# Head mixing of a talking-heads attention block: from 120-row blocks over the whole array to 60-row blocks on quarter tiles, with raw scores per head sent through DRAM

**Profiler page.** The page is one execution under the profiler, slowest core; times in us unless marked ns, Lnnn a source line. Parts: engine busy times, 40 slices in busy tenths (PEclk is TensorE's granted clock), DMA queues, the critical chain, the costliest instruction groups (busy, mean ns, idle before and its releaser), DMA issues. The chain is left out here.

```text
span 2559.4 us, 61856 instructions
## 1 busy us (share of the span) xinstructions
PE 2488.2 (97%) x20864; PEld 2355.1 (92%) x20864; DVE 1787.0 (70%) x5534; ACT 1123.2 (44%) x3855; POOL 794.0 (31%) x1760
## 2 busy tenths in 40 slices
PE   8699999999999999999999997899999999999998
PEld 8599999999999999999999997799999999999997
DVE  4577777777777777777777775767676767676763
ACT  3255555555555555555555555333333333333331
POOL 2355445454555455544555453000000000000000
PEclk9799999999999999999999998999999999999998
DMA  5012000000000000000000000101010101011100
GB/s 166 13 40 61 16 18 17 15 16 18 17 14 16 18 18 14 18 16 18 15 16 16 18 17 25 25 21 33 21 32 21 32 21 33 22 31 26 27 21 18
DMA packets 83075, 65.22 MB, mean 25 GB/s; under 512 B 7882, under 2 KB 82586, under 8 KB 82978
## 3 DMA queue, kind: packets, MB, share of 16 engines
q1 hardware_dynamic: 81922, 63.06, 8.9%
q0 software_dynamic: 1056, 1.07, 0.2%
HBM read 46.06 MB, written 18.04 MB: 25 GB/s over the span
## 5 line engine op out<-in xcount | busy, mean ns | idle before, releaser
L489 ACT ACTIVATE at_ex<-at_bank,at_shift 120x165 f32<-120x165 f32 x1088 | 417.6, 392 | 223.2 <-POOL at_shift L423 221.4
L658 PE MATMUL at_bank<-co_kron,at_ex 121*83 121x120 f32 (+1 forms) x4352 | 509.2, 266 | 0.0
L646 PE MATMUL at_bank<-at_kt,at_qg 128*120 128x166 f32 x2176 | 493.6, 308 | 5.0 <-DVE at_qg_r L615 4.9
L647 PE MATMUL at_bank<-at_kt_r,at_qg_r 128*120 128x166 f32 x2176 | 484.8, 304 | 0.0
L658 PEld LDWEIGHTS at_bank<-co_kron,at_ex 121*83 121x83 f32 (+1 forms) x4352 | 476.3, 152 | 0.3 <-issue 0.3
L429 POOL TENSOR_TENSOR at_ex<-at_ex,at_scale 120x495 f32<-120x495 f32 (+1 forms) x384 | 370.8, 966 | 168.7 <-DVE at_scale L564 168.6
L891 ACT ACTIVATE ex_act_g<-ex_bank 128x480 f32<-128x480 f32 x264 | 150.8, 571 | 608.4 <-PE ex_bank L96 608.4
L646 PEld LDWEIGHTS at_bank<-at_kt,at_qg 128*120 128x120 f32 x2176 | 339.4, 183 | 22.3 <-issue 16.6
L1014 DVE TENSOR_TENSOR ex_hid<-ex_act_g,ex_bank 128x480 f32<-128x480 f32 x264 | 171.2, 649 | 262.4 <-ACT ex_act_g L891 262.2
L647 PEld LDWEIGHTS at_bank<-at_kt_r,at_qg_r 128*120 128x120 f32 x2176 | 353.0, 183 | 0.0
L557 DVE TENSOR_REDUCE at_neg_max<-at_bank 120x3 f32<-120x495 f32 (+1 forms) x384 | 240.7, 627 | 139.7 <-PE at_bank L647 139.4
(11 more groups left out here) (199 smaller groups left out, 5305.0 us busy)
## 6 DMA issues: line engine op xcount, KB each, us to landing
ex_h<-h_scratch SPq DMA_DIRECT2D x22, 360.0 KB, 3.8
ex_hres<-h_scratch SPq DMA_DIRECT2D x22, 360.0 KB, 3.8
out<-ex_y SPq DMA_DIRECT2D x88, 90.0 KB, 1.7
em_x<-in_xT SPq DMA_DIRECT2D x32, 216.0 KB, 2.6
at_tok<-in_txt SPq DMA_DIRECT2D x64, 96.0 KB
at_res<-in_txt SPq DMA_DIRECT2D x64, 96.0 KB
h_scratch<-at_hout SPq DMA_DIRECT2D x64, 96.0 KB
at_tok<-h_scratch SPq DMA_DIRECT2D x64, 27.8 KB
```

The costliest lines, as they stand in the source:

```text
L489: last = act.activation(ex[0:HQ, j % EX, k, :], ps_s[b][0:HQ, k * SE:k * SE + S], ACT.Exp, bias=shift[:, b, k:k + 1], accum_out=total[:, b ...
L646: pe.matmul(out, qg[:, pa, t * HQ:(t + 1) * HQ], kt[:, pa, :], start=True, stop=False)
L647: last = pe.matmul(out, qg_r[:, pa, t * HQ:(t + 1) * HQ], kt_r[:, pa, :], start=False, stop=True)
L658: last = pe.matmul(bank_[b][0:keys.stop - keys.start, n * HQ:(n + 1) * HQ], ex[0:HQ + 1, j % EX, n, keys], kron[:], start=True, stop=True)
```

**Old kernel.**

| what | value |
|---|---|
| time, median of 3 | 2565.6 us |
| time of the profiled execution | 2561.21 us |
| its span | 2559.4 us |
| mean granted TensorE clock | 0.986 |
| PE busy | 2488.2 us, 97% |
| DVE, ACT, POOL busy | 1787.0, 1123.2, 794.0 us |
| queue q1: packets, MB, share of 16 engines | 81922, 63.06, 8.9% |

**Reference program.**

```python
h = concatenate([tokens(x), txt], axis=1)              # [64, 165, 192]
n = layernorm(h)
qkv = (n @ Wqkv + bqkv).reshape(B, S, 3, H, dh).transpose(2, 0, 3, 1, 4)
q, k, v = qkv[0] * dh ** -0.5, qkv[1], qkv[2]
attn = einsum('bhqd,bhkd->bhqk', q, k)
attn = einsum('bhqk,hg->bgqk', attn, Wl) + bl          # first mix of the heads
attn = softmax(attn, axis=-1)
attn = einsum('bhqk,hg->bgqk', attn, Ww) + bw          # second mix
out = einsum('bhqk,bhkd->bqhd', attn, v).reshape(B, S, D)
h = h + out @ Wproj + bproj
h = h + experts(layernorm(h))   # 1 shared + 2 of 3 routed experts, all computed
```

**Change tried.** The queries are no longer scaled per mixed head. TensorE computes the raw scores of each head with 32-row products: four row strips, three blocks of 55 queries, even and odd heads told apart by queries whose other 16 rows are zeroed. ScalarE and VectorE copy the scores to SBUF, SyncE stores them in a DRAM scratch as [query, head, key] and loads them back with 60 partitions = 5 queries x 12 heads, once for rows 0 to 59 and once for rows 64 to 123. The first mix is then a 60-row product with a Kronecker matrix in quarter tiles 0 and 3 of the array (rows and columns both lower, or both upper). The second mix is cut into three blocks of 55 keys and two halves of 5 queries, and its products use the two other quarter tiles; both mixes of a slot are issued interleaved. The values product takes 55 keys, 32 columns and 85 queries, for each half. The second mix has one pair of PSUM banks instead of two. Most work of an image moves one or more slots earlier or later.

Lines that are only removed in functions shown above are left out of the diff.

```diff
...
-VW = 32
-HB = VW // DH
+VW = 2 * DH
 VZ = H * VW + VW - DH
-KB = -(-S // 2)
-KEYS = (slice(0, KB), slice(KB, S))
+HS = QS // 2
+HU = H * HS
+KB = S // 3
+KP = 64
+QB = S // 3
+TH = TILES * HS
+HEADS = (0, 1, 8, 2, 3, 10, 4, 5, 9, 6, 7, 11)
...
-        x = (sb("x_hi", [DM, SE], F32R), sb("x_lo", [DM, SE], F32R), sb("x_rest", [2 * DR, SE], F32R))
-        q, q_r = sb("q", [DM, SQ]), sb("q_r", [DR, SQ])
-        kt, kt_r = sb("kt", [DM, 2, SE]), sb("kt_r", [2 * DR, 2, SE])
-        qg, qg_r = sb("qg", [DM, 2, H * SQ]), sb("qg_r", [2 * DR, 2, H * SQ])
-        v = sb("v", [KB, 2, 2, D])
-        vz = sb("vz", [KB, 2, VZ])
-        neg_max, lifted, shift = (sb(n, [HQ, 2, GROUP]) for n in ("neg_max", "lifted", "shift"))
-        total, scale = sb("total", [HQ, 2, GROUP]), sb("scale", [HQ, 2, GROUP])
+        x = (sb("x_hi", [DM, 3 * KP], F32R), sb("x_lo", [DM, 3 * KP], F32R), sb("x_rest", [2 * DR, 3 * KP], F32R))
+        q_even, q_odd, q_rest = sb("q_even", [DM, S]), sb("q_odd", [DM, S]), sb("q_rest", [2 * DR, S])
+        k_main, k_rest = sb("k_main", [DM, S]), sb("k_rest", [2 * DR, S])
+        sc = sb("sc", [128, 3, 2, 3 * S])
+        lg = sb("lg", [128, 2, TILES, S])
+        vz = sb("vz", [128, 4, 3, VZ])
+        neg_max, lifted, shift = (sb(n, [128, 2, GROUP]) for n in ("neg_max", "lifted", "shift"))
+        total, scale = sb("total", [128, 2, GROUP]), sb("scale", [128, 2, GROUP])
         ex = sb("ex", [128, EX, GROUP, S])
-        am = sb("am", [KB, 2, 2, H * SQ])
-        o = (sb("o_hi", [DM, SE], F32R), sb("o_lo", [DM, SE], F32R), sb("o_rest", [2 * DR, SE], F32R))
+        am = sb("am", [128, 2, 3 * H, TH])
+        o = (sb("o_hi", [DM, SQ], F32R), sb("o_lo", [DM, SQ], F32R), sb("o_rest", [2 * DR, SQ], F32R))
...
+            def put_scores(n, p, b):
+                wait(sp, s_lg[b], 32 * (n - 1))
+                sp.sem_inc(s_go_dma, 1)
+                sp.wait_ge(s_sc0, 3 * n + b + 1)
+                sp.wait_ge(s_sc1, 3 * n + b + 1)
+                for r in range(4):
+                    sp.dma_start(scores_dram[p, QB * b:QB * (b + 1), 3 * r:3 * r + 3, :].rearrange("q h k -> q (h k)"),
+                                 sc[64 * (r % 2):64 * (r % 2) + QB, b, r // 2, :]).then_inc(s_put[b], 16)
+            def get_scores(n, p, b):
+                sp.wait_ge(s_put[b], 64 * (n + 1))
+                sp.sem_inc(s_go_dma, 1)
+                wait(sp, s_s, GROUPS * (n - 1) + (1, 2, 4)[b])
+                units = scores_dram[p].rearrange("(u s) h k -> u (s h) k", s=HS)
+                first, end = QB // HS * b, QB // HS * (b + 1)
+                for r in range(2):
+                    lo = first + (first + r) % 2
+                    hi = end - (end - 1 + r) % 2
+                    sp.dma_start(lg[64 * r:64 * r + HU, p, lo // 2:(hi - 1) // 2 + 1, :],
+                                 units[lo:hi:2].rearrange("u x k -> x u k")).then_inc(s_lg[b], 16)
...
+                p = (u + 1) % 2
                 if has(i - 1):
                     wait(sp, s_resb, 2 * (i - 1))
                     sp.dma_start(res[:, 0, :], txt[bass.ds(i - 1, 1)].rearrange("a t d -> (a t) d")).then_inc(s_res, 16)
                     sp.dma_start(res[0:NC, 1, :], h0[bass.ds(i - 1, 1)].rearrange("a t d -> (a t) d")
                                  ).then_inc(s_res, 16)
-                if has(i - 3):
-                    out_image(i - 3)
-                if has(i + 3):
-                    sp.wait_ge(s_xhat, 2 * (i + 3))
-                    load_tokens(i + 3)
+                if has(i + 1):
+                    put_scores(i + 1, p, 0)
+                if has(i - 2):
+                    out_image(i - 2)
+                if has(i + 1):
+                    get_scores(i + 1, p, 0)
+                    for b in (1, 2):
+                        put_scores(i + 1, p, b)
+                        get_scores(i + 1, p, b)
+                if has(i + 4):
+                    wait(sp, s_xhat, 2 * (i + 4))
+                    load_tokens(i + 4)
...
+                if j < 3 and has(i + 1):
+                    act.wait_ge(s_sc, 3 * (i + 1) + j + 1)
+                    wait(act, s_put[j], 64 * (i + 1))
+                    act.activation(sc[0:KP + QB, j, 0, :], ps_o[0:KP + QB, 0, 0:3 * S], ACT.Copy).then_inc(s_sc0, 1)
...
+                if j == 3 and has(i + 2):
+                    act.wait_ge(s_qk, i + 3)
+                    wait(act, s_sc, 3 * (i + 2))
+                    kr = blocks(ps_q[DR:, 6 * (KB + 1):9 * (KB + 1)], KB + 1, KB)
+                    act.activation(blocks(k_main[:], KB, KB), blocks(ps_q[:, 3 * (KB + 1):6 * (KB + 1)], KB + 1, KB),
+                                   ACT.Identity, bias=bk[:]).then_inc(s_k, 1)
+                    for half in range(2):
+                        act.activation(blocks(k_rest[half * DR:(half + 1) * DR, :], KB, KB), kr, ACT.Identity,
+                                       bias=bkr[DR:, :]).then_inc(s_k, 1)
...
+            def queries(n):
+                dve.wait_ge(s_k, 3 * (n + 1))
+                main, rest = ps_q[:, 0:3 * (KB + 1)], ps_q[0:DR, 6 * (KB + 1):9 * (KB + 1)]
+                for odd, dst in enumerate((q_even, q_odd)):
+                    dve.tensor_scalar(blocks(dst[:], KB, KB), blocks(main, KB + 1, KB), bq[:], even[:, odd:odd + 1],
+                                      ALU.add, ALU.mult).then_inc(s_q, 1)
+                for odd in range(2):
+                    dve.tensor_scalar(blocks(q_rest[odd * DR:(odd + 1) * DR, :], KB, KB), blocks(rest, KB + 1, KB), bqr[:],
+                                      even[0:DR, odd:odd + 1], ALU.add, ALU.mult).then_inc(s_q, 1)
+            def keys_values(n, u):
+                dve.wait_ge(s_vmm, n + 1)
+                wait(dve, s_av, n - 3)
+                lower, upper, every = slice(0, KP), slice(KP, 2 * KP), slice(0, 2 * KP)
+                for rows, slot_, src, cols in ((every, 0, every, slice(0, D)), (lower, 1, upper, slice(0, D)),
+                                               (upper, 1, lower, slice(0, D)), (lower, 2, lower, slice(D, 2 * D)),
+                                               (upper, 2, lower, slice(D, 2 * D))):
+                    dve.tensor_tensor(win(u, rows, slot_), per_head(ps_q[src, cols]), per_head(bv[src, :]), ALU.add
+                                      ).then_inc(s_v, 1)
...
+                    dve.tensor_copy(mixed_to(pn, 2, 1, ja), mixed(ps_m[1], 1, ja)).then_inc(s_m1, 1)
+                if j < 3 and has(i + 1):
+                    dve.wait_ge(s_sc, 3 * (i + 1) + j + 1)
+                    wait(dve, s_put[j], 64 * (i + 1))
+                    dve.tensor_copy(sc[0:KP + QB, j, 1, :], ps_o[0:KP + QB, 1, 0:3 * S]).then_inc(s_sc1, 1)
...
-                if j in share and has(i + 1):
-                    if j == 0:
-                        dve.wait_ge(s_q, 2 * (i + 2))
-                        wait(dve, s_s, GROUPS * i)
-                    for g in share[j]:
-                        dve.tensor_scalar(head(qg[:, 1 - pa, :], g), tiles(q[:]), wls[:, g:g + 1], None, ALU.mult
-                                          ).then_inc(s_qg, 1)
-                        dve.tensor_scalar(head(qg_r[0:DR, 1 - pa, :], g), tiles(q_r[:]), wls_r[:, g:g + 1], None, ALU.mult
-                                          ).then_inc(s_qg, 1)
...
+            def scores(n, b):
+                if b == 0:
+                    pe.wait_ge(s_k, 3 * (n + 1))
+                    pe.wait_ge(s_q, 4 * (n + 1))
+                    wait(pe, s_h1, 2 * (n - 2))
+                else:
+                    pe.wait_ge(s_sc0, 3 * n + b)
+                    pe.wait_ge(s_sc1, 3 * n + b)
+                for m, (q, k) in enumerate(((q_even, k_main), (q_odd, k_main), (q_rest, k_rest))):
+                    for r in range(4):
+                        rows = slice(32 * r, 32 * r + 32)
+                        last = pe.matmul(ps_o[64 * (r % 2):64 * (r % 2) + QB, r // 2, m * S:(m + 1) * S],
+                                         q[rows, QB * b:QB * (b + 1)], k[rows, :], start=True, stop=True)
+                last.then_inc(s_sc, 1)
+            def logits_and_mix(n, p, j, im, jm):
+                nl, nm = 0, 0
+                if has(n):
+                    nl = len(group_tiles(j))
+                    if j in (0, 1, 3):
+                        pe.wait_ge(s_lg[(j + 1) // 2], 32 * (n + 1))
+                    wait(pe, s_exp, GROUPS * n + j - 1)
+                if has(im):
+                    nm = len(group_tiles(jm))
+                    pe.wait_ge(s_norm, GROUPS * im + jm + 1)
+                    wait(pe, s_m0, GROUPS * im + jm)
+                    wait(pe, s_m1, GROUPS * im + jm)
+                pe.sem_inc(s_go, 1)
+                for k in range(max(nl, nm)):
+                    if k < nl:
+                        for r in range(2):
+                            last = pe.matmul(ps_s[j % 2][64 * r:64 * r + 64, k * S:(k + 1) * S], kron_l[64 * r:64 * r + HU, :],
```

(135 more changed lines are left out.)

228 lines of the change are left out of this document (78 added, 150 removed).

**After the run.** The edit cost 7.2% of the run time.

The kernel became slower: 2750.89 us (median of 4 runs, 2745.84 to 2752.78) against 2565.26 us beside it, a ratio of 1.0724 with a 95% interval of 1.0705 to 1.0743. The forecast was 2,240 us, at most 2,460.

The account below looks back on a forecast made before the run. TensorE, busy all 400 us of a steady stretch, was taken as the bound. Per image 6.8 + 1.8 + 2.9 + 4.1 = 15.6 us, plus 2 to 3 of waits, about 18 against 23.1: 2,240 us, range 2,120 to 2,460.

Parts of the forecast that it names:

- allowance for waits: Per image, on top of 15.6 us of TensorE work: 2 to 3 us for waits from new coupling, giving about 18 us.
- single banks: Second mix: with single banks each slot waits for ScalarE's copy; priced only within the 2 to 3 us of waits.
- several slots of slack: Trip of the scores through DRAM: has several slots of slack; priced only within the 2 to 3 us of waits.
- VectorE's total: VectorE, busy 294.72 of 400 us, loses 24 query scalings of 0.3 to 0.376 us each, so is no limit.
- The 50 ns: Both mixes: 34 + 102 short quarter-tile matmuls, overlapping like the values product's strips, cost about 50 ns each, 6.8 us.
- The values product: Per image on TensorE: 72 value matmuls of half the columns take about 2.9 us; before, 2.4 us for 48 matmuls.
- The scores: Per image on TensorE: the 36 score matmuls add about 1.8 us.
- The projections and transposes: The rest of TensorE's work per image, 4.1 us, stays as it was.
- The lower clock: TensorE, now waiting in each slot, is granted the lower clock; part of the slower case, chance of slower 0.19.
- The prediction's way to the other side: Row halves don't overlap or the clock drops: 27 us per image, about 2,800 us; chance of slower 0.19.

**Why the prediction was wrong.**

The forecast was 2,240 us, from 18 us per image: 15.6 us of work on TensorE and 2.4 us of waits. The kernel took 2750.89 us, with 25.5 us per image against 23.1 before. What failed was the allowance for waits, meant for single banks, for scores copied out between slots and for the trip through DRAM. From 400 to 1200 us TensorE stood 7.0 us per image, 5.7 of them for VectorE's copy out of the second mix's bank, and the slower clock beside the waits (0.89 granted, against 1.00 before) cost about 2 more, an estimate from 18.6 us of busy time per image against 16.5 at clock 1.00 (below): 9 us where 2.4 were allowed.

**The main cause.** The change made TensorE's own work shorter but tied each slot to the other engines, by two links. The larger is the trip of the scores through DRAM, 218 us: with its stores and loads left out the kernel took 2532.5 us, already 1% below the kernel before. The second mix's single set of banks costs 118 us more: with a second bank for VectorE's part, and still no trip, it took 2414.32 us. Together that is 337 of the 511 us between forecast and result. The slowdown also goes when only part of the trip's cost is taken out and the bank is given back: with the tokens loaded first the kernel took 2633.67 us, with the second bank too 2543.96 us, 0.9937 times the kernel before. The second bank alone, with the trip as it was, was not run. The two kernels without the trip were run once each; the four runs of the kernel with tokens first lie 35 us apart, so these prices are known to some tens of microseconds.

**The trip through DRAM was said to have several slots of slack.** It has, for the scores: from 400 to 1200 us TensorE is never shown waiting for a load of them. The step missed what else shares the queue. SyncE issues in the order of its rows and stands at the loads for the store before them, 94 times in 800 us and 235.2 us in all (L397); the tokens of a later image are issued behind the third round, and VectorE stood 3.56 us for them in the image shown, with the next maximum and the copy that frees a bank behind it. TensorE then stood 6.11 us. With the tokens in a second buffer and at the head of the step, 117 of the 218 us came back. The order of stores and loads by itself was worth 87 us with the tokens last and nothing with them first. For the other 101 us there is a place but no cause: with the tokens first TensorE's waits other than for VectorE's copy are 83.0 us in 800, and 38.3 without the trip, 2.5 against 1.1 us per image, which is about 90 us over 64 images. Most of them recur every four images at the same places of the loop body; why the trip makes them longer was not tested.

**The single banks were named and priced too low, and the wait was put on the wrong engine.** The prediction had each slot wait for ScalarE's copy. With the second bank on VectorE's part and one bank left for ScalarE's, the profile puts only 5.9 us in 800 down to ScalarE's copy; what TensorE had waited for was VectorE's. With two pairs a copy may be late by a slot. With one, the block of the next slot starts when VectorE has done its maximum (0.67 us), its reciprocal and its copy (0.32 us), and before them what is left of the last slot, among it, in some slots, 1.87 us of value copies or 1.8 us of query copies. The prediction looked at VectorE's total, which fell from 1787.0 to 1561.5 us, and concluded that it was no limit. The total isn't what counts here: without DRAM TensorE waited 126.2 us in 800 for that copy, 3.6 us per image, on an engine that was busy 59% of the stretch. The copy out is what TensorE waited for, but because of its place in VectorE's order and not because of its own 0.32 us.

**The quarter tiles did what was forecast, and the price came out right by luck.** Row halves and column halves overlap: 24 matmuls of both mixes take 1.10 us, 46 ns each at a granted clock of 1.00, where 50 were assumed. One after the other, at the 0.28 us that a full-array matmul of 166 columns took before (six in 1.70 us), their 2,070 columns would take 3.5 us (an estimate). At 1.10 us per block both mixes take about 6.4 us per image instead of 16.6. The 50 ns had been read from the values product as a price per matmul, although the trace has two records for each of the program's matmuls here: its 48 records are 24 matmuls of 166 columns at 100 ns. The matmuls of the mixes move 86 columns in the mean, so half the columns made good for a price twice too low. The values product took about 2.4 us of matmuls against 2.9. The scores were priced too low: their matmuls move 165 columns each, 12 of them take about 1 us, so 3.1 us per image against 1.8. The projections and transposes, which were to stay at 4.1 us, take about 4.5. TensorE's work at a granted clock of 1.00 is about 16.5 us per image instead of 15.6; that is 0.9 of the 7.5 us that were missed.

**The lower clock was named as a danger, and it came with the waits.** In the 6.11 us gap the granted clock fell from 1.00 to 0.50 and stayed there until 1012, 3.6 us into TensorE's next work, and the block of both mixes took 2.00 us instead of 1.10. Over 400 to 1200 us the clock was 0.89, and 1.00 before the change, where TensorE never stood. Where trip and bank wait were both gone it was 0.97, and TensorE's busy time per image 17.2 us instead of 18.6. So the clock costs about 1.4 us per image between these two. No run held the clock and kept the gaps, but it rose each time gaps were taken out, from 0.89 to 0.92 without the trip and to 0.97 with the bank too; so its cost is contained in the prices of the two links above. The sum of the gaps alone does not set it: with the body of two images TensorE stood 179.5 us in 800 at 0.94, with four and one bank 165.6 us at 0.92, both without the trip. The prediction's way to the other side, row halves that don't overlap or the lower clock at 27 us per image and about 2,800 us, is near the measured time for a reason that is only half right: the halves do overlap. Its own prices, for 70 products of 165 columns, 174 short ones and the 4.1 us, add up to 27.9 us.

**What is left.** From 2414.32 us to the forecast are 174 us, 2.7 us per image. There TensorE is busy 17.2 us per image where 15.6 were forecast, and stands 3.6 where 2.4 were allowed. Of the 3.6, VectorE's score copies are 1.0 (39.9 us in 800). Another 2.0 (75.7 us in 800) are waits that recur every four images at fixed places of the loop body, the longest, about 3.5 us, where the body turns; the kernel before had no idle time of TensorE at all in its steady stretch. If they went and nothing took their place, that would be some 126 us (an estimate, 2.0 us times 64). One rival is out: TensorE as the limit, since nothing of its work changed between 2751 and 2414 us. The other, that instructions are loaded again in each turn of the body, is open: with a body of two images the kernel took 2530.72 against 2532.5 us, but the packets on the instruction queue stayed at 333 against 315, so the packets themselves were never taken away. A second bank for ScalarE's part as well was not tried.

**What to carry to other kernels.**

When the busiest engine is made faster by smaller tiles, list what each of its blocks now waits for within the same slot, and follow each waited-for instruction through everything that stands before it on its engine or queue; a low busy share there, 59% here, is no comfort. A bank that loses its second buffer, and a small load that moves behind a store's completion in one queue, cost 1.8 us per image each here. Before paying for a gain on TensorE with banks, check whether the copy out has slack of a whole slot. And when the profile puts a wait down to some operation, see whether the same block elsewhere starts before that operation: if it does, the wait is for something else.

**What was not expected of the hardware.**

- Quarter tiles overlapped well with float32 operands: 24 matmuls, 2,070 columns in all, in 1.10 us, against 0.28 us for a single one of 128 rows and 166 columns before.
- Row strips of 32 overlapped as well: four score matmuls of 165 columns took 0.32 us (1001.24 to 1001.56), about as long as one full matmul before (0.28 us).
- Halving the loop body, from four images to two, left the packets on the instruction queue at 333 against 315; before the whole change, with 222 matmul records per image instead of 527, there were 36.
- Without the trip and with the second bank, TensorE stood about 3.5 us at each turn of the four-image body, 10 times in 800 us, and the profile named an operation for it that the block doesn't need. Before the change, with a body of two images, it stood at none.
